# A recurrent scan with an FFN between its stages: one of 32 coupling matmuls moves behind the first half's signal

### What is the reference?

```python
def _derivative(q, p, drive, coupling, bias):
    i_couple = jnp.tanh(q) @ coupling.T
    dq = q - q ** 3 / 3.0 - p + drive + i_couple + bias
    dp = EPSILON * (q + ALPHA - BETA * p)
    return (dq, dp)
...
dq1, dp1 = _derivative(q, p, drive, coupling, bias)
dq2, dp2 = _derivative(q + 0.5 * DT * dq1, p + 0.5 * DT * dp1, drive, coupling, bias)
dq3, dp3 = _derivative(q + 0.5 * DT * dq2, p + 0.5 * DT * dp2, drive, coupling, bias)
dq4, dp4 = _derivative(q + DT * dq3, p + DT * dp3, drive, coupling, bias)
q_next = q + DT / 6.0 * (dq1 + 2 * dq2 + 2 * dq3 + dq4)
...
h = jax.nn.silu(gate) * up
y = jnp.einsum('bsi,hi->bsh', h, w_down)
rms = jnp.sqrt(jnp.mean(y * y, axis=-1, keepdims=True) + EPS)
return y / rms
```

### Which lines change?

The four matmuls of weight part 0, first input half, second output half (`couple(s, 0, 0, 1)`) are split. Three of them stay where they were, ahead of the wait for the second half's low part; the fourth (output tile 1 of the half, input tile 1) goes behind the four matmuls that end with the first half's signal. The number of matmuls, their operands and their results stay, as do all waits and signals.

```diff
-            def couple(s, part, k_half, n_half, tanh_parts=2):
+            def couple(s, part, k_half, n_half, tanh_parts=2, parts=range(2 * HC)):
...
-                for c in range(HC):
-                    for kt in range(k_half * HC, (k_half + 1) * HC):
+                for n, (c, kt) in enumerate((c, kt) for c in range(HC) for kt in range(k_half * HC, (k_half + 1) * HC)):
+                    if n in parts:
...
                 couple(s, 0, 0, 0)
-                couple(s, 0, 0, 1)
+                couple(s, 0, 0, 1, parts=range(3))
                 pe.wait_ge(now.tanh_lo, 2 * s + 2)
                 couple(s, 0, 1, 0).then_inc(now.first_half, 1)
+                couple(s, 0, 0, 1, parts=[3])
                 couple(s, 1, 1, 1)
                 couple(s, 0, 1, 1).then_inc(now.second_half, 1)
```

### Where does the old version spend its time?

One profiled execution on the slowest core, in us unless ns is written; L12 is line 12 of the kernel. 1 busy time (PEld: TensorE's weight loads), 2 busy tenths in 40 slices (PEclk: granted clock), 3 DMA queues, 4 the chain that ended last, 5 costly groups with the idle time before them and its releaser, 6 DMA issues.

```text
span 1506.8 us, 90757 instructions
## 1 busy us (share of the span) xinstructions
PE 1413.9 (94%) x36992; PEld 1395.7 (93%) x36992; DVE 1450.1 (96%) x11277; ACT 718.9 (48%) x4836; POOL 12.2 (1%) x38
## 2 busy tenths in 40 slices
PE   0277999999999999999999999999999999999998
PEld 0166999999999999999999999999999999999998
DVE  6999999999999999999999999999999999999991
ACT  2144454545454554545454555545445455544541
POOL 0000000000000000000000000000000000000000
PEclk9999999999999999999999999999999999999999
DMA  9500000000000000000000000000000000000000
GB/s 250 135 7 3 15 8 7 4 25 4 21 8 22 7 4 25 4 22 7 22 8 4 25 4 23 6 21 7 5 25 4 25 4 22 7 4 25 4 21 22
DMA packets 13524, 32.70 MB, mean 22 GB/s; under 512 B 1712, under 2 KB 6064, under 8 KB 12976
## 3 DMA queue, kind: packets, MB, share of 16 engines
q1 hardware_dynamic: 13104, 26.89, 6.8%
HBM read 22.69 MB, written 4.19 MB: 18 GB/s over the span
## 4 chain that ended last, share of the span: by engine, by line
PE 87%; DVE 8%; issue 0%; ACT 0%; POOLq 0%; DVEq 0%; POOL 0%; ACTq 0%
PE scan_ps L520 51%; PE gu_ps L297 22%; PE y_ps L309 14%; DVE th L592 1%; DVE q_stage L630 1%; DVE with_q L586 1%; DVE q_sq L596 1%; DVE scan_ps L604 1%; DVE q_stage L628 1%; DVE q_cub L599 1%; DVE p_part L586 1%; DVE with_p L586 0%; DVE q_raw L630 0%; DVE q_raw L628 0%; DVE p_state L708 0%
## 5 line engine op out<-in xcount | busy, mean ns | idle before, releaser
L520 PE MATMUL scan_ps<-th,wscan 128*128 128x32 f16 (+1 forms) x32768 | 1005.9, 175 | 86.8 <-ACT th L558 86.3
L520 PEld LDWEIGHTS scan_ps<-th,wscan 128*128 128x128 f16 x32768 | 923.7, 96 | 104.4 <-ACT th L558 94.5
L558 ACT ACTIVATE th<-q_stage 128x16 f16<-128x16 f32 x1536 | 318.9, 208 | 525.0 <-DVE q_stage L628 525.0
L297 PE MATMUL gu_ps<-hist,wffn 128*128 128x128 f32 x2816 | 503.3, 284 | 0.0
L297 PEld LDWEIGHTS gu_ps<-hist,wffn 128*128 128x128 f32 x2816 | 393.9, 192 | 0.0
L592 DVE TENSOR_TENSOR th<-t,th 128x16 f16<-128x16 f32 x2048 | 357.0, 174 | 0.6 <-ACT t L560 0.2
L309 PE MATMUL y_ps<-wffn,h 128*128 128x128 f32 x1408 | 323.6, 313 | 0.0
L560 ACT ACTIVATE t<-q_stage 128x16 f32<-128x16 f32 x1536 | 306.1, 199 | 0.0
L309 PEld LDWEIGHTS y_ps<-wffn,h 128*128 128x128 f32 x1408 | 209.5, 189 | 0.4 <-DVE h L325 0.4
L558 ACT ACTIVATE th<-q_raw 128x16 f16<-128x16 f32 x512 | 106.2, 207 | 213.0 <-DVE q_raw L628 175.2
L375 ACT ACTIVATE sum_r<-dr,constant 128x64 f32<-128x64 f32 x528 | 174.2, 333 | 7.4 <-DMA dr<-drive 7.4
(11 more groups left out here) (33 smaller groups left out, 535.5 us busy)
## 6 DMA issues: line engine op xcount, KB each, us to landing
raw<-packed SPq DMA_DIRECT2D x11, 768.0 KB, 8.6
dr<-drive SPq DMA_DIRECT2D x34, 128.0 KB, 3.2
sc<-scales SPq DMA_DIRECT2D x11, 384.0 KB, 9.0
xres<-x SPq DMA_DIRECT2D x16, 256.0 KB, 3.7
out<-osb SPq DMA_DIRECT2D x16, 256.0 KB, 2.9
coup<-coupling_t SPq DMA_DIRECT2D x1, 1024.0 KB, 14.5
q_raw<-cond_t SPq DMA_DIRECT2D x1, 16.0 KB, 1.9
bias<-bias_t SPq DMA_DIRECT2D x1, 2.0 KB, 1.7
```

Source lines behind the costliest of these rows:

```text
L297: i = nc.tensor.matmul(gu_ps[b][:, half * P:(half + 1) * P], wffn[:, u, j * P:(j + 1) * P], hist[1 - f.parity][:, kt].rearrange("p t b -> ...
L520: i = nc.tensor.matmul(to if both else to[:, 0], wscan[:, w, part, kt, cols], moving if both else moving[:, 0], start=first, stop=last, sk ...
L558: nc.scalar.activation(th[s % 2][:, c, 0, :], q[:, c, :], ACT.Tanh, scale=1.0 / S).then_inc(now.tanh_hi, 1)
```

### How fast was the old version?

| | before |
|---|---|
| time, median of 3 | 1509.6 us |
| the profiled execution: its time / its span | 1508.73 us / 1506.8 us |
| busy in the span: PE / DVE / ACT | 94% / 96% / 48% |
| L520 coupling matmuls | x32768, mean 175 ns, 1005.9 us |
| L297 + L309 FFN matmuls | x4224, 503.3 + 323.6 us |
| PE idle before L520, put down to ACT th | 86.3 us, of which one wait 64.5 us |
| chain that ended last: L520 / L297 / L309 | 51% / 22% / 14% |
| granted TensorE clock | 0.999 |

### What happened to the run time?

Slower: a run takes 0.84% more time than it did.

| | before | after |
|---|---|---|
| time, median | 1509.57 us (4 runs) | 1522.2 us (4 runs, 1521.89 to 1522.73) |
| ratio to before, 95% interval | | 1.0084 [1.0072, 1.0096] |
| span of the profiled execution | 1506.8 us | 1520.1 us |
| granted TensorE clock | 0.999 | 0.999 |

The account below looks back on a forecast made before the run. The prediction took 1,024 stages of about 1.35 us, each waiting for the last, to bound the kernel. Loss 2.5 us (likely half of up to 5) less gain 1 us made net +1.5 us: 1511 us, range 1503 to 1518.

Parts of the forecast that it names:

- the step that said which delays a stage absorbs: In the scan's stages: most absorb a second sum up to 0.026 us late; some 200 have no slack.
- That TensorE was about to wait, or just waited, for the low part: At the four matmuls closing the first half: TensorE is about to wait, or just waits, for the second half's low part.
- The first signal comes earlier in some stages, 1 us gained: First half's signal: about 0.01 us gained in part of 256 first stages of a step and 64 first-block stages, 1 us.
- The second signal comes up to 0.026 us later: Second half's signal: up to 0.026 us later where TensorE waits for the low part; the delay lands on the second sum.
- Most stages absorb it, since the next subtraction waits for the first half's tanh: After the late second sum: most stages lose nothing, because the next subtraction waits for the first half's tanh anyway.
- Some 200 stages with an extra operation on VectorE pass the delay on: Stages with an FFN or output operation on VectorE: no slack, loss up to 5 us, half of it likely, 2.5 us.
- The strongest slower case, 1514.8 us: TensorE already waits in every stage, the second half is the full 0.026 us late, 200 stages pass it on; slower 0.35.

### Why the change cost 12.6 us, and where the prediction failed

The prediction was 1511 us, range 1503 to 1518, and no change as the likeliest; measured were 1522.2 us, 0.84% slower. It was wrong, in the step that said which delays a stage absorbs.

Some words for what follows. The "low part" of a half is what VectorE's subtraction makes from the two tanh of that half; the "second subtraction" is that of the second half, and its two tanh are ScalarE's third and fourth activation of a stage. The "first sum" and "second sum" are VectorE's two `tensor_reduce`. A time step has four stages. "Extra" stages, 205, are second stages of a step in which VectorE also has an operation for the FFN or the output; "plain" ones have none. The first block has no FFN beside it. All distances are means over the stages, from start to start.

**The main cause.** The change puts 13 instead of 12 matmuls behind TensorE's wait for the second half's low part, so the second half's signal, and the second sum with it, comes a whole matmul later, 0.025 us. With the order of the matmuls untouched and only that wait put one matmul earlier, the kernel took 1528.04 us, against 1508.65 for the kernel before measured beside it. With the matmul moved but another put into the gap ahead of the wait, it took 1508.39 us. Two engines read the late second sum. ScalarE, which had reached its third activation at its own pace, now comes to it just when the sum lets it, and then issues the fourth later: without that wait the changed kernel took 1514.16 us, against 1508.27 for the kernel before measured beside it, so 6.7 of the 12.6 us go with it. VectorE needs the sum for the square, and in its order an extra operation stands behind the sum as well; 5.9 us remain with ScalarE freed, in the extra stages and in the third stage of each step. (TensorE waits for the second sum too, ahead of its fifth matmul, but that one starts 0.62 us behind the first sum in the third stages, long after the second sum's end at 0.41 before and 0.43 after.)

**That TensorE was about to wait, or just waited, for the low part: right.** It was read from two stages in which the distance from the second subtraction to the end of the matmuls was 0.53 and 0.52 us, though one subtraction came later. In the plain stages it stood at that wait for 0.004 us before the change, and in the first block not at all. The distance went from 0.526 to 0.551 us with the change. With the moved matmul left out altogether it was 0.525 us, and the time fell by only 2.6 us for 1,024 matmuls.

**The first signal comes earlier in some stages, 1 us gained: right, but outweighed.** From the second subtraction to the next first sum it took 0.565 us before and 0.559 after in the first block, 0.574 and 0.566 in the extra stages, and 0.553 and 0.551 in the plain ones. Leaving the moved matmul out gives the same 0.558, 0.567 and 0.551, so the gain is that of a matmul less ahead of the first signal: about 62 x 0.006 + 205 x 0.008 = 2.0 us outside the plain stages. It is already taken off in the growth of the stages given below.

**The second signal comes up to 0.026 us later: right, and in full.** First sum to second sum went from 0.193 to 0.218 us in the plain stages.

**Most stages absorb it, since the next subtraction waits for the first half's tanh: this is the step that failed.** It holds for the first subtraction. Only the first stages of a step (1.374 to 1.375 us) and the 34 plain second ones absorb the delay; the third grew by 0.013 us, the fourth by 0.017, the first block's by 0.020. The second subtraction was left out. It comes 0.233 us behind the fourth activation in both kernels, and the third activation waits for the second sum. Before, ScalarE issued its third and fourth activation at its own pace, 0.106 us apart. In the third and fourth stages the third activation started 0.269 us behind the second sum where it could have started at 0.241, the distance of the first activation from the first sum. The slack of 0.028 us looked larger than the delay of 0.025. Yet when the delay had eaten nearly all of it (0.243 us were left), the fourth activation came 0.121 us behind the third instead of 0.106, as the second, behind a first that always has to wait, comes at 0.122. This made the second subtraction 0.014 to 0.016 us later, and everything that VectorE does behind it.

In the first stages of a step, where the third activation stood 0.283 us behind the second sum, the slack was enough. In the first block it was 0.256 us: there the third activation itself came later (0.118 instead of 0.106 us behind the second), and the fourth once more (0.122 instead of 0.108 us behind the third).

With ScalarE released from the second sum, its third and fourth activation taking the first half's sums instead, and all else as in the changed kernel, 1514.16 us were measured; the same release in the kernel before changed nothing (1508.13 us against 1508.27). The fourth stages went back from 1.374 to 1.352 us. The third ones stayed at 1.358, for there a second path is as late: the local terms start 0.034 us behind the end of the cube, which needs the square, which needs the second sum. They came at 0.919 us behind the first sum after the change, at 0.906 before it, and still at 0.918 with ScalarE released. So the square had the slack in the fourth stages but not in the third. What the change would cost with VectorE's path freed alone was not measured.

**Some 200 stages with an extra operation on VectorE pass the delay on: right, but sized too small.** It was priced at half of 200 x 0.026 us, 2.5 us. The 205 such stages grew by 0.021 us each, 4.3 us: behind the second sum VectorE runs its extra operation, the square and the first subtraction at the same distances before and after (0.125, 0.30 and 0.10 us in the stages with an output operation), with nothing to absorb a delay.

**The strongest slower case, 1514.8 us, was too mild for the same reason:** it let the 200 stages alone pay. With the growth that was measured, the sum is 1509.6 + 751 x 0.010 (the plain stages) + 205 x 0.021 + 62 x 0.020 = 1522.6 us.

One statement ahead of the prediction is wrong: the last of the groups with weight part 1 (second input half, second output half) multiplies both parts of tanh and not the high part alone, and so stands behind the wait.

From one matmul to the next it takes 0.026 us here (0.82 us for 32). The Trainium skill, "TensorE: Matmul & The Clock Gate", section "Back-to-back issue gap", gives about 25 ns as the floor between small matmuls, and the trace agrees. The Trainium skill, "Perfetto Trace Analysis", section "Identifying the Most-Contended Engine", would judge TensorE's headroom by how much of its peak FLOPs a kernel reaches and by the busy share of its weight loads, rather than by that of its matmuls. Here the two busy shares are alike, 93 and 94% of the span. Leaving out 1,024 of 36,992 matmuls, 2.8%, gave back 0.18% of the time, so the measurement decides: a high busy share of the loads doesn't by itself make TensorE the limit of these stages, though with 0.004 us of standing in a plain one it has little room.

### What carries over to other kernels?

In a ring of engines that wait for one another, find for each wait who comes last, and count what stands ahead of it and behind it. Taking a matmul away ahead of a wait at which TensorE stood gave back 0.0025 us here; one more behind it made the signal 0.025 us later. That holds for what is taken away: there is room for more work ahead of a wait only as far as the engine stands there.

Before a signal is made later, follow every reader of what it releases, and not only the first: here two engines read the second sum, and freeing the one that was left out gave back 6.7 of 12.6 us. Two paths can be late together, and then freeing one gives nothing back, as in the third stages. A mean over unlike stages hides this, so take the distances by kind of stage. And a slack may not be free down to its last bit: here the activation behind one that started just as it was released came 0.015 us later than behind one that had not waited.

### What did the runs show of the hardware that was not expected?

- ScalarE, 128x16 tanh: 0.106 us from one start to the next where the earlier one had not waited, 0.122 us where it had. This held in the plain stages of all eight kernels: first to second activation 0.122; second to third 0.106, except with two matmuls moved, where the third itself is late; third to fourth 0.105 to 0.106, but 0.121 to 0.122 where the third started at most 0.245 us behind the second sum (0.117 is the mean over all plain stages after the change). Why the waiting one delays the next was not measured.
- A TensorE that stands at a wait between coupling matmuls shows no idle time on the page: 1429.1 us busy against 1413.9 for the same matmuls, and an idle time before them of 84.9 us against 86.8. The standing shows in the distance from the low part's subtraction to the next FFN load, and in the starts of the weight loads: from the last ahead of the wait to the second behind it 0.055 us before and 0.070 after in the plain stages, where two steps of the pace are 0.051.
